# Folded keys of the first attention group made before the expert tiles, value copies ahead of the first exponentials

### What is the reference?

```python
x = x + tanh(g_xattn[0]) * L0_xattn(layernorm(x), ctx)
x = x + tanh(g_ffn[0])   * L0_ffn(layernorm(x))      # experts, top 2
x = x + tanh(g_xattn[1]) * L1_xattn(layernorm(x), ctx)
...
def L0_ffn(x):                       # tokens are 2048 rows
    global_idx, weights = _route(tokens, ...)
    h = gelu(einsum('nd,edh->enh', tokens, W1) + b1[:, None, :])
    out_all = einsum('enh,ehd->end', h, W2) + b2[:, None, :]
    return sum(weights[..., None] * out_all[global_idx, arange(N)[:, None]], axis=1)

def L1_xattn(x, context):            # context: 16 x 77 x 96
    q, k, v = x @ Wq, context @ Wk, context @ Wv     # 16 heads of 64
    attn = softmax(einsum('bhid,bhjd->bhij', q, k) * 64 ** -0.5)
    return einsum('bhij,bhjd->bhid', attn, v).reshape(...) @ Wo + bo
```

### What was edited?

- The transposed weights wqT and wkT are loaded earlier, to an area of their own, and `folded_weights` runs at the start of the expert phase, no longer among the tiles of the second half; the splits on ACT and DVE move with it.
- The folded keys of group 0 are made at once from them, ten heads ahead of the ranks of the second half and six behind, in a buffer of their own (`k1_first`), all copied by ACT; before, ACT and DVE took turns. PE waits for the last copy before the first slot tile, and ACT's tanh of the second half comes behind the copies.
- At the end of the expert phase PE goes straight to the front's transposes and then the first four value units; ACT copies the values ahead of the first exponentials.
- The mixed rows of the second part move from tiles 19 and 20 to 18 and 19, `front_a` from 21 to 20 and `front_b` from 22 to 21. These count from 0.

```diff
-        wqT = nc.alloc_sbuf_tensor_at("wqT", [P, C1, D], F32, offset=top[0] + 3 * 4 * INNER)
-        wkT = l1raw[:, 1, 0:C1 * DC].rearrange("p (c d) -> p c d", c=C1)
...
+        wqT = nc.alloc_sbuf_tensor_at("wqT", [P, C1, D], F32, offset=back_at)
+        wkT = nc.alloc_sbuf_tensor_at("wkT", [P, C1, DC], F32, offset=back_at + 4 * C1 * D)
...
+        k1_first = place("k1_first", [P, H, GB, SP], F32, s)
...
+        def folded_rows(g):
+
+            return k1_first if g == 0 else k1[g % 2]
+
+        def by_act(g, n):
+
+            return n if g == 0 else H + 8 * (g - 1) + n
+
+        def by_dve(g, n):
+
+            return 0 if g == 0 else 8 * (g - 1) + n
+
+        def first_bank(h):
+
+            return (0, 1, 4, 5)[h % 4]
...
-                    sp.dma_start(wqT[:, :, :], a["wqT"]).then_inc(ld.l1raw, 16)
-                    sp.dma_start(wkT, a["wkT"]).then_inc(ld.l1raw, 16)
...
+            sp.wait_ge(ld.xrest, 16)
+            sp.dma_start(wqT[:, :, :], a["wqT"]).then_inc(ld.xrest, 16)
+            sp.dma_start(wkT[:, :, :], a["wkT"]).then_inc(ld.xrest, 16)
...
+                    if i == 0 and G == 0:
+                        value_copies(0, 0)
                     if i < GB:
                         exps(i, (0, 1))
                     if i == 0:
...
+            def folded_weights_hi():
+
+                for j in range(4):
+                    act.wait_ge(h64.qmm, j // 2 + 1)
+                    copy(folded(0, j), ps[0:DC, 4 * (j // 2) + j % 2, :].rearrange("p (c d) -> p c d", c=4)).then_inc(su.hi, 1)
+
+            def first_keys():
+
+                for h in range(H):
+                    act.wait_ge(h64.kmm, h + 1)
+                    copy(k1_first[:, h, :, :].rearrange("p b t -> p (b t)"), ps[:, first_bank(h), 0:GB * SP]).then_inc(h64.q, 1)
...
                 if run:
                     tanh(2)
+                else:
+                    folded_weights_hi()
                 turned(2 * run + 1, 0)
                 turned(2 * run + 1, 1)
+                if run == 0:
+                    first_keys()
                 tanh(2 * run + 1)
                 for h in range(2):
                     hh = 2 * run + h
                     for i in range(TILES[run]):
...
-                        if hh == 1 and i in (5, 6, 12, 13):
-                            j = (5, 6, 12, 13).index(i)
-                            act.wait_ge(h64.qmm, j // 2 + 1)
-                            copy(folded(0, j), ps[0:DC, 2 + j % 2, :].rearrange("p (c d) -> p c d", c=4)).then_inc(su.hi, 1)
...
-                def own_values(g, part):
+                def value_copies(g, part):
+
                     if g == 0 and part == 0:
                         act.wait_ge(mo.ys, 16 * stores(2))
                     for i in range(4 * part, 4 * part + 4):
                         act.wait_ge(h64.vmm, 8 * g + i + 1)
                         copy(v1[0:SK, i // 2, 8 * (i % 2):8 * (i % 2) + 8, :].rearrange("p h d -> p (h d)"),
                              ps[0:SK, 2 + i % 4, :]).then_inc(h64.v, 1)
+
+                def own_values(g, part):
+
+                    if g or part:
+                        value_copies(g, part)
                     if g < NG - 1:
...
-                folded_keys(0, 0)
-                folded_keys(0, 1)
                 front(2 * NG)
                 for g in range(0, NG - 1):
...
                 hh = 2 * run
+                if run == 0:
+                    folded_weights(0)
+                    folded_weights(1)
                 second_bias(hh)
                 add_bias(hh)
                 turn(hh + 1, 0)
                 turn(hh + 1, 1)
                 logits(hh + 1)
+                if run == 0:
+                    first_keys(range(0, 10))
                 ranks(hh + 1)
+                if run == 0:
+                    first_keys(range(10, H))
+                    pe.wait_ge(h64.q, H)
                 for i in range(3):
...
-                        if hh == 1 and i in (3, 10):
-                            folded_weights(i // 10)
                 pe.wait_ge(mo.ye, T + nt)
 
+            def first_keys(units):
+
+                ct = tuple(c_[0:DC, 0:GB, :].rearrange("p b t -> p (b t)") for c_ in (chi, clo))
+                pe.wait_ge(su.lo, 2 * NG)
+                for h in units:
+                    if h >= 4:
+                        pe.wait_ge(h64.q, h - 3)
+                    split3(ps[:, first_bank(h), 0:GB * SP],
+                           tuple(w_[0:DC, h // 8, (h % 8) * P:(h % 8) * P + P] for w_ in l1w), ct).then_inc(h64.kmm, 1)
+
             def folded_weights(j):
 
-                pe.wait_ge(ld.l1raw, 64)
-                if j == 0:
-                    pe.wait_ge(mo.xb, 4)
-                else:
-                    pe.wait_ge(su.lo, NG + 2)
+                pe.wait_ge(ld.xrest, 48)
                 for h in range(8 * j, 8 * j + 8):
                     rows = slice(64 * (h % 2), 64 * (h % 2) + 64)
                     at = h % 8 // 2 * P
-                    ins = pe.matmul(ps[0:DC, 2 + h % 2, at:at + P], wkT[rows, h // 2, :], wqT[rows, h // 2, :],
+                    ins = pe.matmul(ps[0:DC, 4 * j + h % 2, at:at + P], wkT[rows, h // 2, :], wqT[rows, h // 2, :],
                                     start=True, stop=True)
                 ins.then_inc(h64.qmm, 1)
...
-                def own_values(g, part):
+                def value_units(g, part):
 
                     for i in range(4 * part, 4 * part + 4):
-                        if i >= 4 and g < NG - 1:
...
+                def own_values(g, part):
+
+                    if g or part:
+                        value_units(g, part)
                     if g == 0 and part == 0:
                         front(2 * NG + 1)
                     if g < NG - 1:
...
-                                     xT[(g + 2 * NG) % 2][:, b * P:b * P + P], k1[g % 2][:, 4 * u:4 * u + 4, b, :],
+                                     xT[(g + 2 * NG) % 2][:, b * P:b * P + P], folded_rows(g)[:, 4 * u:4 * u + 4, b, :],
...
-                folded_keys(0, 0)
-                folded_keys(0, 1)
                 front(2 * NG)
+                value_units(0, 0)
                 for g in range(0, NG - 1):
...
                 bias8(hh, 1)
+                if run == 0:
+                    for j in range(4):
+                        folded_weights_lo(j)
                 for part in range(4):
                     route(hh + 1, part)
...
-                            if run == 0 and i in (7, 8, 14, 15):
-                                folded_weights_lo((7, 8, 14, 15).index(i))
-                            if run == 0 and i in (19, 20):
-                                combine(hh - 1, 1, i - 19)
+                            if run == 0 and i in (18, 19):
+                                combine(hh - 1, 1, i - 18)
                             if hh == 3 and i == 0:
                                 heads8_weights(1)
                             if hh == 3 and 3 <= i < 5:
                                 key_lo(1, i - 3)
-                            if run == 0 and i == nt - 2:
+                            if run == 0 and i == nt - 3:
                                 dve.wait_ge(mo.x, hh)
                                 front_a(0, n)
-                            if run == 0 and i == nt - 1:
+                            if run == 0 and i == nt - 2:
                                 front_b(0, n)
                             if hh == 3 and i == 6:
                                 combine(2, 0, 0)
...
                 front_a(1, 2 * NG + 1)
-                folded_keys(0, 0)
-                folded_keys(0, 1)
                 front_b(1, 2 * NG + 1)
```

More of the change, by code:

```diff
@@ L721, in split_values @@
             def split_values():
-                pool.wait_ge(ld.l1raw, 64)
+                pool.wait_ge(ld.l1raw, 32)
                 split_chunk(l1raw[0:DC, 2, :], DC, l1w[0][0:DC, 2, :], l1w[1][0:DC, 2, :], 1, wr.l1, 1)
@@ L746, in _ @@
                 if g == 0:
-                    pool.wait_ge(ld.l1raw, 96)
+                    pool.wait_ge(ld.l1raw, 64)
                     pool.tensor_scalar(bo[:, :], bo[:, :], tg[:, 0, 1:2], None, ALU.mult).then_inc(su.zero, 1)
@@ L817, in front, with attend @@
                     copy(xhi[:, :], front_bank(n)).then_inc(fr.hi, 1)
-            def attend(hs, G, scale, outputs, own_values):
+            def attend(hs, G, scale, outputs, own_values, value_copies):
                 def exps(i, units):
@@ L1013, in outputs @@
                             .then_inc(h64.oT, 1)
-                folded_keys(0, 0)
-                folded_keys(0, 1)
                 front(2 * NG)
                 for g in range(0, NG - 1):
-                    attend(h64, g, D64 ** -0.5, outputs, own_values)
+                    attend(h64, g, D64 ** -0.5, outputs, own_values, value_copies)
                     front(g + 2 * NG + 2)
                 gate_exp(0)
-                attend(h64, NG - 1, D64 ** -0.5, outputs, own_values)
```

(33 more changed lines are left out.)

### What did one profiled run look like?

How to read it: one execution, slowest core, us unless ns; L and a number is a source line. 1 busy time by engine, 2 the same in 40 slices (tenths; PEclk the granted TensorE clock), 3 DMA queues, 4 the chain that set the end, 5 groups by cost and what they waited for, 6 DMA issues and landing times.

```text
span 784.7 us, 17363 instructions
## 1 busy us (share of the span) xinstructions
PE 669.0 (85%) x6445; PEld 557.1 (71%) x6445; DVE 454.6 (58%) x1408; ACT 395.8 (50%) x969; POOL 311.4 (40%) x266
## 2 busy tenths in 40 slices
PE   3799995589999799899998999884699868999894
PEld 3587773379999778688786854563589756777784
DVE  5375768533224668666675667755433334778783
ACT  4475542145566366365665666421155744666471
POOL 4654431725143338123141337502224446545032
PEclk9998998579999999999999999995599987999997
DMA  6543751866775301000000020003357553331001
GB/s 171 153 117 67 209 169 38 257 165 177 230 207 148 88 15 34 1 1 2 1 1 1 2 80 2 1 1 96 110 136 225 162 161 96 115 75 42 3 15 41
DMA packets 60717, 70.93 MB, mean 90 GB/s; under 512 B 7051, under 2 KB 40859, under 8 KB 60635
## 3 DMA queue, kind: packets, MB, share of 16 engines
q1 hardware_dynamic: 57563, 63.52, 28.7%
q0 software_dynamic: 3072, 6.30, 2.7%
HBM read 48.89 MB, written 20.91 MB: 89 GB/s over the span
## 4 chain that ended last, share of the span: by engine, by line
PE 67%; DVE 17%; issue 5%; DMA 4%; ACT 3%; SPq 2%; POOL 1%; POOLq 0%; ACTq 0%; DVEq 0%
PE banks L1439 8%; PE banks L1455 7%; PE banks L1554 4%; PE banks L1276 4%; PE banks L1253 4%; PE banks L1165 3%; PE banks L1563 3%; PE banks L1574 3%; PE banks L1123 3%; PE banks L1231 3%; PE banks L1125 3%; PE banks L1124 3%; PE banks L1265 3%; PE banks L1607 2%; DVE rr L1901 2%
## 5 line engine op out<-in xcount | busy, mean ns | idle before, releaser
L962 ACT ACTIVATE hT<-banks,wup 128x128 f32<-128x128 f32 x304 | 86.5, 368 | 74.4 <-PE banks L1439 60.0
L893 ACT ACTIVATE pT<-banks 77x512 f32<-77x512 f32 x128 | 69.2, 590 | 58.8 <-PE banks L1253 56.8
L1439 PE MATMUL banks<-xTs,wup 128*128 128x128 f32 x608 | 85.0, 286 | 3.2 <-issue 3.2
L701 POOL DMA_INDIRECT xs<-xn,slot x48 | 46.8, 974 | 102.1 <-DVE ysb L2216 52.2
L606 POOL TENSOR_TENSOR kbd<-k,const 96x1248 fp32r<-96x1248 f32 x32 | 72.8, 2285 | 32.6 <-PE banks L1253 30.1
L661 POOL TENSOR_TENSOR sh<-sh,rd 128x616 f32<-128x616 f32 x32 | 38.9, 1216 | 112.1 <-DVE rd L1858 111.8
L1439 PEld LDWEIGHTS banks<-xTs,wup 128*128 128x128 f32 x608 | 78.4, 202 | 4.5 <-issue 4.2
L1455 PE MATMUL banks<-wd,hT 128*128 x608 | 80.8, 277 | 0.3
L2216 DVE COPY ysb<-banks 128x128 f32<-128x128 f32 x76 | 22.1, 291 | 91.9 <-PE banks L1455 82.8
L1455 PEld LDWEIGHTS banks<-wd,hT 128*128 128x128 f32 x608 | 73.8, 192 | 1.1 <-issue 0.8
L586 POOL TENSOR_TENSOR rstd<-vv,const 128x4 f32<-128x4 f32 x24 | 25.4, 1060 | 115.8 <-DVE vv L1805 115.5
(11 more groups left out here) (323 smaller groups left out, 1570.7 us busy)
## 6 DMA issues: line engine op xcount, KB each, us to landing
wup<-in_up SPq DMA_DIRECT2D x76, 258.0 KB
q<-queries SPq DMA_DIRECT2D x21, 256.0 KB, 4.3
queries<-qc SPq DMA_DIRECT2D x8, 512.0 KB
wd<-in_down SPq DMA_DIRECT2D x8, 512.0 KB
ys<-ysb SPq DMA_DIRECT2D x16, 256.0 KB
k<-keys SPq DMA_DIRECT2D x24, 156.0 KB, 3.6
xs<-zt SPq DMA_DIRECT2D x2, 1472.0 KB, 10.7
keys<-kc SPq DMA_DIRECT2D x8, 312.0 KB
```

Of the source, the lines that this page charges most:

```text
L701: pool.indirect_dma_start(xs[hh], bass.IndirectOffsetOnAxis(ap=idx[hh % 2][k_][:, t:t + 1], axis=0), xn8[hh % 2][:, t, :], None).then_inc( ...
L893: act.activation(pT[b % 2][0:SK, u, :], ps[0:SK, 2 + u % 2, :], ACT.Exp, scale=D8 ** -0.5)\
L962: ins = act.activation(hT[T % 3][:, c, :], ps[:, T % 2, c * P:c * P + P], func, bias=wup[T % NW][:, HID + c:HID + c + 1])
L1439: ins = pe.matmul(ps[:, T % 2, c * P:c * P + P], w_[:, c * P:c * P + P], xTs[T % 3][:, :], start=True, stop=True)
```

### How long did it take before?

| | before |
|---|---|
| time, median of 3 runs | 780.34 us (780.26 to 781.79) |
| the profiled execution | 786.76 us, span of its profile 784.7 us |
| PE matmul busy | 669.0 us (85%) |
| PE weight load busy | 557.1 us (71%) |
| DVE / ACT / POOL busy | 454.6 / 395.8 / 311.4 us |
| chain that ended last, PE share | 67% |
| chain that ended last, DVE / DMA / ACT share | 17% / 4% / 3% |

### What was predicted before the run?

TensorE was taken to bound the kernel on both sides of the change, with 67% of the chain of waits. The sum 780.3 - 7.2 - 2.4 + 0.5 + 0.5 was given as about 771.5 us, range 767.5 to 775.5.

### Faster or slower?

The kernel now needs 1.5% less time.

| | before | after |
|---|---|---|
| time, median | 781.07 us (780.26 to 782.31, 4 runs) | 768.33 us (766.96 to 770.42, 4 runs) |
| ratio | | 0.9848, 95% interval 0.9827 to 0.9869 |
| the profiled execution, its span | 786.76, 784.7 us | 768.22, 766.1 us |

What follows compares the result with a forecast made beforehand.

Steps and rivals of the forecast that it cites:

- the sixteen keys at the seam: Between last expert tile and second attention: folded keys, begun at 260.57 us before, are work nothing later needs there.
- the front's transposes at 261.9 us: First TensorE work behind the last tiles; rows moved a step forward delay the last tile's copy, so about 261.9 us.
- values and scores: At the seam behind the transposes: they take some 5 us more before the next group's keys.
- the next group's keys at 267.7: End of the seam: keys start near 267.7 us instead of 276.89, 9.2 us sooner, counted as 7.2 after the clock deduction.
- 2 us off for a slow clock: At the seam: TensorE idles about 3 us, then part of the stretch runs slowly; 2 us off the 9.2 us.
- the two blocks of folded weights: In the tile loop: both blocks leave, 1.05 us each and some gap, together 2.4 us gained.
- the keys in front of the first slot tile: Expert phase start: ten keys take 4.3 to 7.8 us, six 2.6 to 4.7, in waits; 0.5 us net loss.
- a faster clock for the first tiles: Start of the expert phase: the busier engine may have its clock up sooner for the first tiles; no size given.
- The 2 us by which the tiles might start late: Expert phase start: first slot tile starts between on time and 2 us late; 1.6 us late if all keys run slowly.
- ACT's tanh and table load: Behind the sixteen key copies on ACT: they add 1.5 us in the bad case, which ends at 781 us.
- DVE and GpSimd in the first attention group: Their work in the first attention group shifts with its inputs; 0.5 us of loss allowed.

### Why was the prediction right, and why the gain was larger than forecast?

The main cause. The kernel took 768.33 us instead of 781.07 because work of TensorE left two places where it was the engine everything waited for, and went into waits that had been empty. With the two re-orderings undone and only the folded weights and keys made early, the kernel took 771.32 us, and the seam, from the last expert tile's up product to the next attention group's first key, took 14.61 us instead of 21.56: 6.95 us less. That this is the length of sixteen keys at full speed (7.00 us where they stood at the seam without a gap) is a coincidence: 10.68 us of keys went, and 3.7 came back, because TensorE then waited 3.60 us for the normalised rows and ran slowly behind the wait. The re-orderings (front steps a tile sooner, value units ahead of the scores) take 3.6 us more off (11.03). With the keys back at the seam and the re-orderings kept, the kernel took 776.42 us and the seam 18.32, 3.2 us under before and 7.3 over the kernel after. The two parts are nearly additive, 7.0 to 7.3 for the keys and 3.2 to 3.6 for the re-orderings, and the work is the larger.

Point by point:

- The prediction said that TensorE bounds the stretch and that the sixteen keys at the seam do nothing needed there. Right, with a limit: once the keys are gone, DVE's rows are what TensorE waits for, so that only 7.0 to 7.3 of their 10.7 us were to be had.
- It put the front's transposes at 261.9 us of the old trace, by way of a last tile copy delayed behind the normalised rows. Right: the copy (258.41) came behind the rows (257.38), and the transposes 6.34 us behind the last up product, at 261.7 on the old scale; the delay is 1.1 us (6.34 against 5.24 until TensorE's next work before).
- It sized values and scores at some 5 us and placed the next group's keys at 267.7, 5.8 us behind the transposes. Measured 4.7: with the value units ahead of the scores, TensorE works through the time in which ACT copies the turned tokens, instead of waiting 0.78 us. This term was 1.1 us too dear, and with the 0.2 of the transposes the keys came 1.3 us sooner than forecast.
- It took 2 us off for a slow clock behind some 3 us of idle time at the seam. This is the step that failed most: the idle time came in pieces of 0.31, 0.25 and 1.46 us, and the kernel after has no slow matmul there. With only the front steps put back TensorE was idle for 3.50 us in one piece and then ran slowly (0.63 us for a matmul of 0.39); with only the value units put back it was idle for 1.58 us and then for another 0.78, and slowed down too. With both in place, as in the kernel after, the clock stayed up. So each re-ordering is worth 2.6 us at the seam by its absence (13.62 and 13.63 against 11.03), of which 1.0 to 1.1 is the wait itself and about 1.5 the clock; without both it is 3.6 and not 5.2, as the seam then slows down once and not twice. The Trainium skill, TensorE: Matmul & The Clock Gate, section "What's actually happening", says that a monitor sets the engine's clock by how busy it has been recently, with two levels, 1.2 and 2.4 GHz. The trace agrees on the two levels: 0.50 of full speed from 160 to 166 us, over the first tiles, where most early keys are absent, 1.00 from 252 to 264 us, over the seam of the kernel after. The same section of the Trainium skill says that the number of slow matmuls at a kernel's start differs from run to run of one kernel. No run here shows that, as each kernel has one profile; but slow stretches lie elsewhere in each profile, in unchanged code too (last section).
- It counted 2.4 us for the two blocks of folded weights in the tile loop. Right: 2.3 by the offsets of the traces.
- It allowed 0.5 us of loss for the keys in front of the first slot tile, named the chance of a faster clock for the first tiles, and gave it no number. There was no loss, but a gain of 0.6: TensorE waited 6.72 us for the routing and 4.67 for the slots' load before, and with the keys in these waits the load still came last (4.20 us of waiting left). The engine's clock was 0.72 instead of 0.51 over the first tiles. With twelve keys left out it was 0.50, and the first slot's transpose came as long after the first scatter as with them (27.68 and 27.69 us). The time of that kernel, 768.58 us, is too uncertain to add to this (3.4 us to each side). The 2 us by which the tiles might start late do not follow from the prediction's own rows: at the slow clock the keys are 12.5 us long and the two waits 11.39, which makes 1.1. ACT's tanh and table load, which it feared behind the copies, lay in a wait: they ended at 157.5 us, and ACT's next work came at 162.74.
- It allowed 0.5 us of loss for DVE and GpSimd in the first attention group. There was none: the offset between the traces stays at 13.5 us from the group's start (267.46 against 280.95, ACT's copy of the second group's turned tokens) to its end (308.90 against 322.38, the third group's).

The terms of the forecast make 8.6 us, which from 780.3 leads to 771.7 and not to the 771.5 that it gives. By the traces 4.8 us are missing in them: the 2 us for the clock, the 1.3 at the transposes, values and scores, the 0.5 and 0.6 at the first tiles and the 0.5 of the first group, less 0.1 for the blocks. That makes 13.4 in all, at the edge of the interval of the ratio (10.2 to 13.5 us); the medians say 12.7, of which 0.7 is only that the kernel before measured 781.07 instead of the 780.34 known ahead. So the range held although the gain at the seam was missed by 3.3 us, more than a third of the forecast gain. The profiles alone would have said 18.6: the profile of before was of an execution 5.7 us over its median.

What the runs do not settle: single re-orderings are worth 2 to 3 us by time, and the intervals of the ratios overlap (0.9849 to 0.9927 with the front steps put back, 0.9833 to 0.9910 with the value units put back, 0.9861 to 0.9930 with both, 0.9827 to 0.9869 for the change). Their order rests on the seam's lengths in one trace each. Early folded weights by themselves were not run; their 2.3 us are read from the traces. And single traces differ in code that the change leaves alone, by more than some of the effects read from them, and no run says why: from the transpose of the fifth slot tile to that of the twenty-ninth, where TensorE waits for the second half's first loads, TensorE took 51.4 us before, 51.8 after, 52.9 with the twelve keys left out, and 50.3 to 50.6 in the other four kernels.

### What carries over to other kernels?

Work that needs only early inputs belongs into the waits of the engine that bounds, and what it is worth is its length at full speed plus the stalls that it causes where it stands: here 7.0 us of work had cost 10.7. Ask then what TensorE waits for once the work is gone: here it was the rows, and only 7.0 to 7.3 of the 10.7 us came off. When four result banks are emptied by two engines in turn, look at what else the second of them does in its order just then; a layer norm between two copies stopped TensorE for 1.9 us. Count the clock with the gaps: taking away a wait in front of a dense stretch can pay more than the wait's own length, here 2.6 us for one of 1.0 to 1.1.

### What did the hardware show that was not expected?

- A slow clock followed waits of 0.34, 1.58 and 0.78 us close together, while waits of 0.31, 0.25 and 1.46 us did not bring it, in otherwise like seams; and the seam with the sixteen keys after 0.35 and 1.53 us of idle time ran at full speed (7.00 us for 48 matmuls). Behind a wait of 3.50 us the slow clock did not stand at once: the first matmuls had their full-speed length, and the slow ones began 1.7 us after the wait (258.12 against 256.39).
- At the second half's first loads a wait of 1.98 us was followed by a slow tile in the kernel after, and one of 1.73 us in the same place was not with the front steps put back:

```profile
214.59 0.33 PE L1465 MATMUL banks<-const,xsb 128*128 128x128 f32 x1 [1.98 <-DMA xsb<-xs]
214.76 1.71 PE L1475 MATMUL banks<-xTs,wup 128*128 128x128 f32 x8
216.26 1.91 PE L1491 MATMUL banks<-wd,hT 128*128 x8
```

```profile
212.75 0.33 PE L1465 MATMUL banks<-const,xsb 128*128 128x128 f32 x1 [1.73 <-DMA xsb<-xs]
212.91 1.06 PE L1475 MATMUL banks<-xTs,wup 128*128 128x128 f32 x8
```

- The clock rose only at about 150 us: in the kernel after TensorE had no gap from 142.1 us on (the gate's products for 3.59 us, then the early keys), and the keys still took 0.46 us a matmul until 149.6 and 0.30 from 150.4.
